# Shifted-window attention: 64-column matmuls grouped, GpSimd's step reordered, x loaded pair by pair

### What does this kernel compute?

```python
# x: (16, 56, 56, 384) f32; 12 heads of 32; windows of 7 x 7 = 49 tokens, shifted by 3
def ref(x, w_qkv, pos_emb, w_out, b_out):
    v = group_norm(x, G=32)                       # over image and the 12 channels of a group
    v = roll(v, (-3, -3), axis=(1, 2))
    q, k, v = split(v @ w_qkv.T, 3)               # cut into 64 windows of 49 tokens, 12 heads
    dots = q @ k.T / sqrt(32) + pos_emb[rel] + mask   # 49 x 49 for each window and head
    out = softmax(dots) @ v
    out = out @ w_out.T + b_out
    return x + roll(out, (3, 3), axis=(1, 2))
```

### Which lines change?

On TensorE the bias matmul of 128 columns becomes two of 64, one for each window's half of the partitions, and the transposed scores of pair t-1 come straight before the scores of pair t; the shift rows come after `attend`. VectorE makes the maxima before `attended_low` and its first unit. ScalarE splits the exponentials in two places. GpSimd makes `rb` first, then `pl`, `xl` and `xb`, the last four pairs ahead instead of three. x is loaded pair by pair, and the normalized x has three buffers instead of two.

```diff
+LEAD = 4
-        xn = sb("xn", [128, 2, NW, N], fp32)
+        xn = sb("xn", [128, KC, NW, N], fp32)
# SyncE
+            def reload(tk, j):
+                odd, p = j // 4, j % 4
+                if tk.last:
+                    return
+                reach(s_xb, 8 * tk.n + j + 1)
+                if p == 0:
+                    reach(s_pj, ROW_FIRST + 13 if tk.first and odd else
+                          (ROW_FIRST if tk.first else unit_count(tk.back, 4 * odd + X_TICK[2], "x", 2)))
+                move_row(sp, x, xs[:, odd, p, :], s_load[odd], p, True, rows_of(ahead(tk), odd))
...
-                        load_row(ahead(tk), odd)
...
+                    if not (tk.last and k + LEAD >= 8):
+                        reload(tk if k + LEAD < 8 else ahead(tk), (k + LEAD) % 8)
# GpSimd, step
-                    if not (tk.last and k >= 4):
-                        x_lows(tk, k)
-                    if not (tk.last and k + 3 >= 8):
-                        residual(t + 3, n, k + 3)
-                    if not (tk.first and k < 1):
-                        split_probabilities(t - 1, ...
-                        pool.wait_ge(s_pl[1], t)
                     pool.wait_ge(s_tc, t + 1)
+                    need(pool, s_st, t)
                     nc.gpsimd.tensor_tensor(
                         rb[:, :, :, :], tq[:, :, :].unsqueeze(2).broadcast_to([128, 2, HH, N]),
...
+                    if not (tk.first and k < 1):
+                        split_probabilities(t - 1, t + 1)
+                        pool.wait_ge(s_pl[1], t)
+                    if not (tk.last and k >= 4):
+                        x_lows(tk, k)
+                    if not (tk.last and k + LEAD >= 8):
+                        residual(t + LEAD, n, k + LEAD)
# ScalarE, step
+                    if not (tk.first and k < 1):
+                        probabilities(t - 1)
                     if not (tk.first and k < 3):
                         attended_high(t - 3)
                     if not (tk.last and k >= 4):
                         units(tk, k, 0)
+                    shift_rows(t)
+                    if not (tk.first and k < 1):
+                        probabilities_high(t - 1)
+                    if not (tk.last and k >= 4):
                         x_highs(tk, k)
                         units(tk, k, 1)
-                    if not (tk.first and k < 1):
-                        probabilities(t - 1)
-                    shift_rows(t)
-                    if not (tk.last and k >= 4):
                         units(tk, k, 2)
# VectorE, step
                     logits(t, tk, k)
                     maxima(t, k)
-                    if not (tk.last and k >= 4):
-                        units(tk, k, 0)
-                    if not (tk.first and k < 3):
-                        attended_low(t - 3)
...
                     maxima_low(t)
+                    if not (tk.first and k < 3):
+                        attended_low(t - 3)
+                    if not (tk.last and k >= 4):
+                        units(tk, k, 0)
# VectorE, x_norm
-                need(dve, s_xh, index - 1)
-                need(dve, s_xl, index - 1)
+                need(dve, s_xh, index - KC + 1)
+                need(dve, s_xl, index - KC + 1)
# TensorE, transposed_scores
                 for hh in range(2):
-                    out = ps_st[:, hh, 0:HH * N]
-                    mm(out, bt[:, kind, :], rb[:, hh, :, :].rearrange("p h n -> p (h n)"),
-                       start=True, stop=False, skip_group_check=True)
+                    for w in range(2):
+                        rows = slice(w * PAD, (w + 1) * PAD)
+                        mm(ps_st[rows, hh, 0:HH * N], bt[:, kind, rows], rb[:, hh, :, :].rearrange("p h n -> p (h n)"),
+                           start=True, stop=False, skip_group_check=True)
+                for hh in range(2):
                     m = score_blocks(ps_st, odd, p, hh, True, start=False, stop=True, skip_group_check=True)
# TensorE, step
+                    if not (tk.first and k < 1):
+                        transposed_scores(t - 1, *back(tk, k, 1))
                     scores(t, tk, k)
...
                         attend(t - 2, *back(tk, k, 2))
+                    shift_rows(t)
                     if not (tk.last and k >= 4):
                         units(tk, k, 1)
-                    if not (tk.first and k < 1):
-                        transposed_scores(t - 1, *back(tk, k, 1))
                     if not (tk.first and k < 3):
                         project_out(t - 3)
-                    shift_rows(t)
```

More of the change, by code:

```diff
@@ L468, in _ @@
             stack_row(0, ROW_FIRST + ROW_UNITS.index(("k", KC - 1)) + 1, 0)
+            def reload(tk, j):
[7 more added lines that the diff above has]
+                move_row(sp, x, xs[:, odd, p, :], s_load[odd], p, True, rows_of(ahead(tk), odd))
+            for j in range(LEAD):
+                reload(Tick(0, 0), j)
             def step(tk):
@@ L539, in _, with split_probabilities @@
             for c in range(KC):
-                x_low(ROW_FIRST - KC + c + 1, c, c % 2, 0, c, 0)
+                x_low(ROW_FIRST - KC + c + 1, c, c, 0, c, 0)
             for c in range(KC):
-                x_low(ROW_FIRST + ROW_UNITS.index(("x", c)) + 1, KC + c, (KC + c) % 2, 1, c, 0)
+                x_low(ROW_FIRST + ROW_UNITS.index(("x", c)) + 1, KC + c, c, 1, c, 0)
             pool.wait_ge(s_pjr, 14)
-            for j in range(3):
+            for j in range(LEAD):
                 residual(j, 0, j)
[L547 to L551, removed]
+            def split_probabilities(t, spread):
+                pool.wait_ge(s_rb, spread)
                 pool.wait_ge(s_ph, t + 1)
@@ L559, in x_lows @@
                     odd = at // 4
-                    x_low(unit_count(tk, at, kind, c), x_units(tk, at, c), (odd + c) % 2, odd, c, x_free(tk, odd))
+                    x_low(unit_count(tk, at, kind, c), x_units(tk, at, c), c, odd, c, x_free(tk, odd))
             def step(tk):
@@ L565, in step @@
                     t = 8 * n + k
-                    if not (tk.last and k >= 4):
-                        x_lows(tk, k)
-                    if not (tk.last and k + 3 >= 8):
-                        residual(t + 3, n, k + 3)
-                    if not (tk.first and k < 1):
-                        split_probabilities(t - 1, n * 6 + 6 + sum(len(x_before(tk, i)) for i in range(min(k + 1, 4) if tk.last else k + 1)))
-                        pool.wait_ge(s_pl[1], t)
                     pool.wait_ge(s_tc, t + 1)
+                    need(pool, s_st, t)
                     nc.gpsimd.tensor_tensor(
@@ L585, in _ @@
                 image(m)
-            split_probabilities(8 * (LAST + 1) - 1, 6 * LAST + 6)
+            split_probabilities(8 * (LAST + 1) - 1, 8 * (LAST + 1))
         @block.scalar
@@ L608, in _ @@
             for c in range(KC):
-                x_high(ROW_FIRST - KC + c + 1, c % 2, 0, c, 0)
+                x_high(ROW_FIRST - KC + c + 1, c, 0, c, 0)
             u = ROW_FIRST
@@ L612, in _ @@
                 if kind == "x":
-                    x_high(u + 1, (KC + i) % 2, 1, i, 0)
+                    x_high(u + 1, i, 1, i, 0)
                 else:
@@ L632, in x_highs @@
                     odd = at // 4
-                    x_high(unit_count(tk, at, kind, c), (odd + c) % 2, odd, c, x_free(tk, odd))
+                    x_high(unit_count(tk, at, kind, c), c, odd, c, x_free(tk, odd))
             def step(tk):
@@ L665, in probabilities, with probabilities_high @@
                                      scale=sc[:, 0:1])
+            def probabilities_high(t):
                 need(act, s_pv, t)
@@ L681, in _ @@
             end = 8 * (LAST + 1)
+            probabilities(end - 1)
             attended_high(end - 3)
-            probabilities(end - 1)
+            probabilities_high(end - 1)
             attended_high(end - 2)
@@ L868, in _ @@
             for c in range(KC):
-                x_norm(u + 1, u % 2, c, c % 2, 0, c)
+                x_norm(u + 1, u % 2, c, c, 0, c)
                 u += 1
@@ L873, in _ @@
                 if kind == "x":
-                    x_norm(u + 1, u % 2, KC + i, (KC + i) % 2, 0, i)
+                    x_norm(u + 1, u % 2, KC + i, i, 0, i)
                 else:
@@ L887, in units @@
                             dve.wait_ge(s_fz, FZ * (tk.ahead_image + 1))
-                        x_norm(base + j + 1, j % 2, x_units(tk, k, i), (odd + i) % 2, tk.ahead_image, i)
+                        x_norm(base + j + 1, j % 2, x_units(tk, k, i), i, tk.ahead_image, i)
                     elif kind == "mean":
@@ L1217, in _ @@
             end = 8 * (LAST + 1)
+            transposed_scores(end - 1, Tick(B - 1, PARTS - 1), 7)
             transpose_attended(end - 3, 5)
             attend(end - 2, Tick(B - 1, PARTS - 1), 6)
-            transposed_scores(end - 1, Tick(B - 1, PARTS - 1), 7)
             project_out(end - 3)
```

### What does the profiler show before the change?

The page is one execution under the profiler, slowest core; times in us unless marked ns, Lnnn a source line. Parts: engine busy times, 40 slices in busy tenths (PEclk is TensorE's granted clock), DMA queues, the critical chain, the costliest instruction groups (busy, mean ns, idle before and its releaser), DMA issues.

```text
span 4583.0 us, 164167 instructions
## 1 busy us (share of the span) xinstructions
PE 4390.2 (96%) x64360; PEld 2981.1 (65%) x64360; DVE 4046.9 (88%) x9283; ACT 2275.8 (50%) x4225; POOL 2282.0 (50%) x1933
## 2 busy tenths in 40 slices
PE   3999999999999999999999999999999999999998
PEld 1666666666666666666666666666666666666665
DVE  5898898989989998898989989899898988999886
ACT  0555555455554545555555455555555555555554
POOL 1455445455554554555455455545545545554454
PEclk9999999999999999999999999999999999999999
DMA  4344344334343433443343443334434433434332
GB/s 122 103 106 107 99 107 116 94 108 114 99 109 105 108 104 103 107 109 98 105 119 95 108 112 100 107 106 108 105 97 109 115 95 107 115 98 108 98 95 60
DMA packets 231099, 478.93 MB, mean 105 GB/s; under 512 B 39009, under 2 KB 140898, under 8 KB 222818
## 3 DMA queue, kind: packets, MB, share of 16 engines
q1 hardware_dynamic: 230338, 468.43, 38.6%
HBM read 159.99 MB, written 77.07 MB: 52 GB/s over the span
## 4 chain that ended last, share of the span: by engine, by line
PE 74%; DVE 16%; issue 7%; ACT 2%; SPq 0%; DMA 0%; POOL 0%; DVEq 0%; POOLq 0%; ACTq 0%
PE ps_pj L1087 24%; PE ps_pj L1083 13%; PE ps_post L1181 13%; PE ps_post L1172 5%; PE ps_sa L1121 4%; PE ps_st L1121 3%; PE ps_pv L1165 2%; DVE mt L928 2%; PE ps_st L1150 2%; PE ps_pv L1164 2%; PE ps_pv L1163 2%; DVE atl L907 2%; DVE mw L917 2%; PE ps_pj L1071 2%; DVE st L701 1%
## 5 line engine op out<-in xcount | busy, mean ns | idle before, releaser
L554 POOL TENSOR_TENSOR pl<-pf,ph 64x588 f16<-64x588 f32 x512 | 732.1, 1430 | 1622.3 <-ACT ph L669 1595.0
L599 ACT ACTIVATE qk<-ps_pj 128x392 f16<-128x392 f32 x768 | 381.9, 497 | 978.7 <-PE ps_pj L1087 978.7
L669 ACT ACTIVATE ph<-ps_st,sc 64x588 f16<-64x588 f32 x1024 | 772.5, 754 | 6.5
L1087 PE MATMUL ps_pj<-xh,wh 128*128 128x392 f16 x2304 | 765.2, 332 | 5.5 <-POOL xl L529 4.6
L1087 PE MATMUL ps_pj<-xh,wl 128*128 128x392 f16 x2304 | 764.6, 332 | 0.0
L1087 PE MATMUL ps_pj<-xl,wh 128*128 128x392 f16 x2304 | 764.5, 332 | 0.0
L575 POOL TENSOR_TENSOR rb<-tq,cst 128x588 bf16<-128x588 bf16 x512 | 701.2, 1370 | 48.1 <-ACT tq L658 8.1
L529 POOL TENSOR_TENSOR xl<-xn,xh 128x392 f16<-128x392 f32 x384 | 343.4, 909 | 599.0 <-DVE vl L860 293.0
L865 DVE TENSOR_TENSOR qk<-ps_pj,qk 128x392 f16<-128x392 f32 x768 | 432.8, 564 | 228.3 <-ACT qk L599 225.4
L664 ACT ACTIVATE pf<-ps_st,sc 128x588 f32<-128x588 f32 x512 | 384.7, 751 | 359.1 <-PE ps_st L1121 359.1
L953 DVE TENSOR_TENSOR pl<-pf,ph 64x588 f16<-64x588 f32 x512 | 543.4, 1061 | 0.5 <-ACT ph L669 0.5
(11 more groups left out here) (107 smaller groups left out, 9582.0 us busy)
## 6 DMA issues: line engine op xcount, KB each, us to landing
stack<-qk SPq DMA_DIRECT2D x1536, 147.0 KB
sx<-in_x SPq DMA_DIRECT2D x66, 1176.0 KB, 7.0
xs<-in_x SPq DMA_DIRECT2D x384, 84.0 KB
out<-xb SPq DMA_DIRECT2D x384, 84.0 KB
xs<-in_x SPq DMA_DIRECT2D x384, 63.0 KB
out<-xb SPq DMA_DIRECT2D x384, 63.0 KB
xs<-in_x SPq DMA_DIRECT2D x128, 66.0 KB
out<-xb SPq DMA_DIRECT2D x128, 66.0 KB
```

What stands on the lines that cost most here:

```text
L554: nc.gpsimd.tensor_tensor(pl[PAD:, :, PAD:PAD + N], pf[PAD:, :, :], ph[PAD:, :, PAD:PAD + N], ALU.subtract).then_inc(s_pl[1], 1)
L669: e = nc.scalar.activation(ph[rows, :, w * PAD:w * PAD + N].rearrange("p (a h) n -> p a h n", a=2), ps_st[rows, :, 0:HH * N].rearrange("p ...
L1087: m = mm(ps_pj[bank][:, 0:RT].rearrange("p (w n) -> p w n", w=NW), wa[:, c, o:o + 128], xa[:, b, c, :, 0:N], **on)
```

### How long did it take before?

| | before |
|---|---|
| median of 3 runs (lowest, highest) | 4586.72 us (4585.05, 4587.34) |
| the profiled execution: its time, its span | 4584.81 us, 4583.0 us |
| granted TensorE clock in it | 0.998 |
| PE busy | 4390.2 us (96%) |
| PE weight loads busy | 2981.1 us (65%) |
| DVE (VectorE) busy | 4046.9 us (88%) |
| ACT (ScalarE) busy | 2275.8 us (50%) |
| POOL (GpSimd) busy | 2282.0 us (50%) |
| chain that ended last, by engine | PE 74%, DVE 16%, issue 7%, ACT 2% |

### What did the forecast say?

The prediction took TensorE to set the pace, with VectorE close behind. From 4587 us it took 70 us for TensorE's crossings and 50 us for VectorE's maxima: about 4470 us, 8 times in 10 between 4390 and 4580.

### What happened to the run time?

The edit saved 5.2% of the run time.

The changed kernel takes 4348.98 us (median of 4 runs, 4340.72 to 4351.15) against 4586.86 us: a ratio of 0.9479, 95% interval 0.9462 to 0.9495, 238 us or 0.46 us a pair less. The forecast was 4470 us. The profiled execution has a span of 4345.4 us at a granted clock of 0.998, as before.

What follows compares the result with a forecast made beforehand.

Steps and rivals of the forecast that it cites:

- the crossing term: On TensorE, fewer crossings between full-width and narrow matmuls: 0.2 us a pair, 100 us over 512 pairs, perhaps 70 kept.
- three such entries per pair become one: 0.2 us less: On TensorE, entries from full-width to narrow matmuls, or back, at about 0.1 us each, fall from three to one per pair.
- The share kept: Of TensorE's 100 us, perhaps 70 reach the end, since VectorE sets the pace in pairs that also measure slabs.
- VectorE's relief: VectorE's 24-element row-maxima operations run beside an idle GpSimd; 0.1 us a pair reaches TensorE, 50 us in all.
- The loads by pair and the third buffer are off the path: Loading x by pair and the third xn buffer were claimed to lie off the path, with no term in the sum.
- The way to a slower kernel: Shift rows after the attended matmuls wait 0.3 us a pair for VectorE's maxima: some 60 us added, about 4640 us; slower 0.15.
- Making four narrow bias matmuls of two wide ones: On TensorE, four 64-column bias matmuls overlap and cost about what two of 128 did; without overlap they add 0.25 us.

### Why was the prediction wrong?

**Main cause.** The measured gain of 238 us is mostly TensorE's: putting back the alternation of wide and narrow matmuls alone cost 151 us of it (4348.98 to 4499.82 us). In that kernel the transposed scores, the transposes and the scores take 2.06 us from projection to projection, against 1.65 us in the changed kernel. The direction of the forecast and its mechanism, fewer crossings between matmuls of 128 and of at most 64 columns, were right. The forecast gain was 120 us; of the 118 us that were missing, 81 are in this term (151 against 70 us) and 36 in all the rest (86 against 50 us).

**The step that failed** is the size of the crossing term: "three such entries per pair become one: 0.2 us less". It measured 0.41 us. The forecast saw the extra 0.1 us on the second bias matmul (0.23 against 0.13 us) and counted one such price for each narrow group. But the second bias matmul shows the cost of going one way, from narrow to wide, and the way in has its own: 24 score matmuls took 0.54 us in two groups behind wide matmuls, and 0.43 us as one group, and they take 0.32 us when narrow ones run already. That is 0.11 us more for each narrow group that follows wide matmuls. The forecast read the 0.43 us as the matmuls' own time, while a crossing was in it. Two visits to narrow matmuls were saved, each with about 0.1 us in and 0.1 us out, hence 0.4 us.

The Trainium skill, "TensorEngine Tiling (Array Packing)", section Key Properties, says that a change of tiling mode, as opposed to a change of tile, drains TensorE. The traces fit it, though they show later starts and not the draining itself, and they give a price: 0.41 us for two visits. With the bias as two matmuls of 128 columns ahead of all narrow ones the time was 4348.59 us, the same, so the count of visits matters and not the width of the bias.

**The share kept** was judged well: 70 of 100 us forecast, 151 of 210 us measured. The reason given, that VectorE sets the pace in the pairs that also measure slabs, is borne out: with the crossings put back, the 238 pairs in which VectorE measures slabs of x for the statistics grew by 0.19 us on average, the other 273 by 0.40 us. In the kernel with the crossings put back the chain that ended last is 83% TensorE; in the changed one it is 52%, and TensorE waits more for VectorE's maxima (39.7 against 23.6 us) and for the loads of the stacks (20.9 against 4.0 us).

**VectorE's relief** was forecast at 50 us. The small operations of the maxima did become shorter by 0.66 us a pair (414, 498 and 372 ns to 253, 184 and 188 ns), as most of them now run while GpSimd rests. All that is not the crossings is worth 86 us (4585.59 to 4499.82 us), in a kernel where these operations are 0.74 us a pair shorter than before, 377 us in all, so most of the relief seems not to reach the end. The other orders, the loads and the buffers are in the 86 us too, and some of them may have cost time, so it is not the price of the relief. That it is VectorE's relief is argued from three readings, not shown alone: the chain of the kernel before ran through the small operations (in one pair 0.69 and 0.83 us of two of them, beside GpSimd); TensorE's wait of 37.9 us there for VectorE's output sums fell to 1.6 us, and that of 37.0 us for the maxima to 23.6 us; and 0.265 us a pair of extra small operations cost the changed kernel 62 us. The two gains may lean on each other, so 151 and 86 us hold for this order of undoing.

The Trainium skill, "SBUF — State Buffer", section Who interferes with whom, tells of a port pair that VectorE and GpSimd share as an exclusive lock, for which a VectorE instruction with two inputs in SBUF contends with a GpSimd instruction that reads SBUF, and a cast can contend too. The 24-element operations fit it: they take 0.18 us alone, and in the kernel before a cast took 0.82 us beside GpSimd's `xl` and a subtraction 0.92 us beside its `xb`. Both end within 0.04 us of the GpSimd operation beside them (2016.47 and 2017.43 us against 2016.44 and 2017.39 us).

**"The loads by pair and the third buffer are off the path"** was too simple. What they gain by themselves was not measured. But with GpSimd's `xl` and `xb` put behind `rb` in the kernel before, with three buffers and loads by row, TensorE waited 1029 us for x and the time was 6207.47 us; with loads by pair and the sums four pairs ahead it was 4898.1 us. They keep the later sums from starving TensorE.

**The way to a slower kernel**, shift rows waiting for the maxima, did not come: TensorE's waits there are 39.7 us in the changed kernel and 37.0 us before. Its figure of some 60 us is what a wait of 0.3 us a pair leaves (154 us) once the 100 us of the matmuls are taken off, not one of 0.3 us "beyond what is saved". Making four narrow bias matmuls of two wide ones cost nothing, as forecast: the four take 0.28 us, less than the 0.49 us of their columns one after another, and with two wide ones the kernel took the same time.

### What carries over to other kernels?

Count the visits of TensorE to narrow matmuls and lay them in one group; read the cost from starts on both sides of a group, by comparing the same matmuls inside a long narrow group and at its edge, since half of the price hides in what looks like the matmuls' own time. When GpSimd and VectorE share a chain of tiny operations, place GpSimd's long work where that chain is not running, and check that the loads and buffers behind the moved work still start early enough. A part of an order that is sound in one kernel can make another a third slower, where the other engines keep their orders.

### What did the runs show of the hardware?

A visit to narrow matmuls costs some 0.2 us here (0.41 us for two), about half on the way in and half on the way out. Once inside, 24 matmuls of 49 columns take 0.32 us, 13 ns each, while 49 columns at 2.4 GHz are 20 ns, so they overlap; that the ones for the two halves of the array do is inferred. Three small VectorE operations without waits between them take 0.29 us together (the median of all pairs), where each of three that wait for the one before starts 0.21 us after it. A VectorE operation of 24 elements that takes 0.18 us alone took 0.82 and 0.92 us beside GpSimd operations on inputs in SBUF, and ended within 0.04 us of them.
